# The join of two stages of a fused four-layer kernel re-ordered, and cosine matmuls in 64-row tiles

## The diff under test

In the attention, the cosine tiles shrink from 128 rows (72 used) to 64 rows with eight products of planes: the ninth, low plane by low plane, is left out. Keys 0 to 511 lie in rows 0 to 63 and keys 512 to 1023 in rows 64 to 127, so the two matmuls of a unit use different rows. The clearing of the tiles is gone, each half-pair is loaded by 12 transfers instead of 6, the loads of values and the stores of attention's output move from SyncE's queue to GpSimd's, and the weights of stage three are loaded ahead of the last pair instead of at the start.

At the join, the meeting between stages three and four is gone, and the order on each engine is new: only the first of the six up blocks of the last chunk's feed-forward stands ahead of the scan block's projections, and the rest follows them. In the scan block of the join, softplus and decay come ahead of the tanh of c on ScalarE, and a semaphore of its own (`act_c`) counts that tanh. The steps within stage four keep their order.

```diff
@@ load_f @@
-            for rep in range(3):
-                sp.dma_start(fq[hh][rep * 24:rep * 24 + 24, :],
-                             fq_planes[:, bass.ds(gh, 1), :, :].rearrange("l o d n -> l (o d) n")).then_inc(f_in[hh], 16)
-                sp.dma_start(fk[hh][rep * 24:rep * 24 + 24, :],
-                             fk_planes[rep, bass.ds(gh, 1), :, :].rearrange("o d n -> (o d) n").partition_broadcast(3)).then_inc(f_in[hh], 16)
+            for c in range(2):
+                for rep, n in enumerate((3, 3, 2)):
+                    at = 64 * c + rep * 24
+                    sp.dma_start(fq[hh][at:at + n * NQ, :],
+                                 fq_planes[0:n, bass.ds(gh, 1), :, :].rearrange("l o d n -> l (o d) n")).then_inc(f_in[hh], 16)
+                    sp.dma_start(fk[hh][at:at + n * NQ, :],
+                                 fk_planes[rep, bass.ds(gh, 1), :, c * 512:(c + 1) * 512].rearrange("o d n -> (o d) n").partition_broadcast(n)).then_inc(f_in[hh], 16)
@@ gpsimd @@
-            for a in fq + fk:
-                pool.memset(a, 0.0).then_inc(rows_cleared, 1)
...
+            load_v(0)
+            with pool.Fori(1, PAIRS) as g:
+                pool.wait_ge(pv_made, 4 + 4 * g)
+                load_v(g)
+                store_att(g - 1)
+            store_att(PAIRS - 1)
@@ sin_pe @@
-                            last = pe.matmul(bank(2 * (u % 2) + c), fq[hh][:, st * P:(st + 1) * P],
-                                             fk[hh][:, c * 512:(c + 1) * 512], start=True, stop=True)
+                            last = pe.matmul(bank(2 * (u % 2) + c), fq[hh][64 * c:64 * c + 64, st * P:(st + 1) * P],
+                                             fk[hh][64 * c:64 * c + 64, :], start=True, stop=True)
@@ gpsimd, the join @@
-            for r in range(2):
-                ffn_pool(B - 1, r)
-            pool.wait_ge(w5_in, W5_IN)
-            scan_pool_1(0, 0)
-            first_pool(0, 1)
-            scan_pool_2(0, 0)
-            meet(pool, 3)
+            ffn_pool(B - 1, 0)
+            pool.wait_ge(w5_in, W5_IN)
+            first_pool(0, 1)
+            scan_pool_1(0, 0)
+            scan_pool_2(0, 0)
+            ffn_pool(B - 1, 1)
@@ scalar, the join @@
-            ffn_act(B - 1, 1, 0, 1)
             act.wait_ge(w5_in, W5_IN)
             router_act()
-            ffn_act(B - 1, 1, 1, 2)
             turned_first_act(0, 0)
-            ffn_act(B - 1, 1, 2, 3)
+            ffn_act(B - 1, 1, 0, 1)
             padded_act(0, 0)
-            ffn_act(B - 1, 1, 3, HT)
             gated_act(0, 0)
             scan_act_1(0, 0)
-            scan_act_2(0, 0)
             steps_act(0, 0)
             rates_act()
             decay_act(0, 0)
-            meet(act, 3)
+            scan_act_2(0, 0)
+            ffn_act(B - 1, 1, 1, HT)
@@ vector, the join @@
-            ffn_dve(B - 1, 1, 0, HT)
+            def chain_dve():
+                scan_dve(0, 0)
+                states_dve(0, 0)
+                ffn_dve(B - 1, 1, 1, 3)
+                gate_dve(0, 0)
+
+            ffn_dve(B - 1, 1, 0, 1)
             conv_dve(0, 0)
+            first_dve(0, 1, before_last=chain_dve)
+            ffn_dve(B - 1, 1, 3, 5)
+            mix_dve(0, 0)
+            ffn_dve(B - 1, 1, 5, HT)
             out_dve(B - 1, 1)
-            scan_dve(0, 0)
-            first_dve(0, 1)
-            states_dve(0, 0)
-            gate_dve(0, 0)
-            mix_dve(0, 0)
-            meet(dve, 3)
@@ tensor, the join @@
-            ffn_up(B - 1, 1, 0, 1)
             pe.wait_ge(w5_in, W5_IN)
             router_pe()
-            ffn_up(B - 1, 1, 1, 2)
+            pe.wait_ge(act_pre, now(5, 2 * B - 1, 5))
             pe.wait_ge(prep5_act, 1)
             turn_first_pe(0, 0)
-            ffn_up(B - 1, 1, 2, 3)
+            ffn_up(B - 1, 1, 0, 1)
             inner_pe(0, 0)
-            ffn_up(B - 1, 1, 3, HT)
-            ffn_down(B - 1, 1, 0, TPC)
             gates_pe(0, 0)
             scan_pe_1(0, 0)
             scan_pe_2(0, 0)
+            ffn_up(B - 1, 1, 1, 5)
             mix_pe(0, 0)
-            meet(pe, 3)
+            ffn_up(B - 1, 1, 5, HT)
+            ffn_down(B - 1, 1, 0, TPC)
```

More of the change, by code:

```diff
@@ L143, in build_program @@
         fq = [take(S // 2).bitcast(BF16) for _ in range(2)]
-        fk = [take(S // 2).bitcast(BF16) for _ in range(2)]
+        fk = [take(S // 4).bitcast(BF16) for _ in range(2)]
         qs = [take(S).bitcast(BF16).rearrange("p (a n) -> p a n", a=2) for _ in range(2)]
@@ L156, in build_program @@
         share = take(S)
+        o += S // 2
         prefetched = o
@@ L333, in build_program @@
         act_a = sem("act_a")
+        act_c = sem("act_c")
         act_b = sem("act_b")
@@ L385, in build_program @@
         stage = sem("stage")
-        rows_cleared = sem("rows_cleared")
         score_made = sem("score_made")
@@ L438, in load_c @@
                 sp.dma_start(dst, src).then_inc(c_in[hh], 16)
-        F_IN, C_IN = 6 * 16, 8 * 16
+        F_IN, C_IN = 12 * 16, 8 * 16
         @block.sync
@@ L510, in _, with pair_sp @@
                     load_norms(0, hh)
[L512 to L519, removed]
+            def pair_sp(g, last=False):
                 for hh in range(2):
@@ L528, in pair_sp @@
                             load_norms(g + 1, hh)
-                if not first:
-                    sp.wait_ge(pv_made, 4 + 4 * g)
-                    load_v(g)
                 for hh in range(2):
@@ L536, in pair_sp @@
                         load_c(sp, g + 1, hh)
-                if not first:
-                    store_att(g - 1)
-            sp.wait_ge(rows_cleared, 4)
             for hh in range(2):
@@ L544, in _ @@
                 load_c(sp, 0, hh)
-            load_v(0)
+            pair_sp(0)
+            with sp.Fori(1, PAIRS - 1) as g:
+                pair_sp(g)
             for dst, src in ((w1, rows(t["L0_attn_W1"])), (w2, rows(t["L0_attn_W2"])), (wm, rows(t["L0_attn_Wm"])),
@@ L554, in _ @@
                 sp.dma_start(wqoT[:, k, NQ:NQ + 1], t["L0_attn_bqo"][k * P:(k + 1) * P].unsqueeze(1)).then_inc(w3_in, 16)
-            pair_sp(0, first=True)
-            with sp.Fori(1, PAIRS - 1) as g:
-                pair_sp(g)
             pair_sp(PAIRS - 1, last=True)
-            store_att(PAIRS - 1)
-            sp.wait_ge(att_out, 16 * (PAIRS + 1))
+            sp.wait_ge(att_out, 16 * PAIRS)
             meet(sp, 2)
@@ L623, in _ @@
             sp.wait_ge(zero_in, 16 * (E + 1))
-            meet(sp, 3)
             def keep(i, r):
@@ L640, in _ @@
             sp.wait_ge(x3_out, 32 * (B + 1))
-            meet(sp, 4)
+            meet(sp, 3)
             ew = lambda w, e, k: w[bass.ds(e, 1)].rearrange("o (k p) n -> p (o k) n", p=P)
@@ L671, in _ @@
             sp.wait_ge(fin_out, 16 * (TILES // TPC))
-            meet(sp, 5)
+            meet(sp, 4)
         @block.gpsimd
@@ L692, in _, with load_v, store_att @@
                                    pattern=[[-1, HD]], channel_multiplier=1).then_inc(fold_made, 1)
+            def load_v(g):
+                pool.dma_start(v_pair, v_pairs[bass.ds(g, 1)].rearrange("o (t p) d -> p (o t) d", p=P)).then_inc(v_in, 16)
+            def store_att(g):
+                pool.wait_ge(att_made, 2 + 2 * g + 2)
+                pool.dma_start(att_pairs[bass.ds(g, 1)].rearrange("o (t p) d -> p (o t) d", p=P), att_s).then_inc(att_out, 16)
+            load_v(0)
[4 more added lines that the diff above has]
+            store_att(PAIRS - 1)
             meet(pool, 2)
@@ L761, in scan_pool_1 @@
                 n = 2 * i + r
-                pool.wait_ge(act_a, now(15, n, 9))
+                pool.wait_ge(act_a, now(13, n, 9))
                 pool.wait_ge(dve_a, now(15, n, 6))
@@ L774, in scan_pool_2 @@
                     pool.wait_ge(dve_a, now(15, n, 10 + k))
-                    pool.wait_ge(act_a, now(15, n, 14 + k))
+                    pool.wait_ge(act_c, now(2, n, 1 + k))
                     pool.tensor_tensor(ct[:, k], ct[:, k], state[:, k], ALU.mult).then_inc(pool_a, 1)
@@ L808, in _ @@
             pool.memset(xpad[:, :, S + 1:S + 2], 0.0).then_inc(prep5, 1)
-            for r in range(2):
-                ffn_pool(B - 1, r)
-            pool.wait_ge(w5_in, W5_IN)
-            scan_pool_1(0, 0)
-            first_pool(0, 1)
-            scan_pool_2(0, 0)
-            meet(pool, 3)
+            ffn_pool(B - 1, 0)
[4 more added lines that the diff above has]
+            ffn_pool(B - 1, 1)
+            pool.wait_ge(dve_out, now(5, 2 * B - 1, 5))
+            for r in range(2):
+                pool.wait_ge(x_out[r], 16 * (B + 1))
+            pool.wait_ge(zero_in, 16 * (E + 1))
             pool.iota(x_token.bitcast(I32), [[P, TILES]], base=0, channel_multiplier=1).then_inc(const6, 1)
@@ L830, in _ @@
             step4_pool(B // 2 - 1, 1, scan=False, first=False)
-            meet(pool, 4)
+            meet(pool, 3)
             for k in range(2):
@@ L848, in _ @@
```

(64 more changed lines are left out.)

## What the kernel has to compute

```python
# layer 1: attention whose scores mix a cosine and a dot product
qq, kq = Q @ Wc2q, K @ Wc2q                      # 8 features a head, 8 heads of 32
fid = (qq . kq) / max(|qq| |kq|, 1e-8)
qw = fid * (1 + 0.1 * sin(pi * fid))
probs = softmax(0.5 * qw + 0.5 * (Q . K) / sqrt(32))
attn = (probs @ V) @ Wo                          # then norm, small FF, norm
# layer 2: silu(x @ wg.T) * (x @ wu.T) @ wd.T    # hidden 768, weights int / 127
# layer 3: norm, in_W, a 3-tap convolution over time, then
dt = softplus(mixed @ dt_W); bt = tanh(mixed @ b_W); ct = tanh(mixed @ c_W)
state = exp(dt * a) * state + dt * bt * mixed    # a scan over 1024 steps
y = (ct * state + d_skip * mixed) * sigmoid(gate)
x2 = x + y @ out_W;  x3 = x2 + gelu(norm(x2) @ f1_W) @ f2_W
# layer 4: top-2 of 8 experts, capacity 1024, hidden 512
```

## Baseline

| | |
|---|---|
| median of 3 runs | 2219.12 us |
| the profiled execution | 2223.14 us, span 2221.4 us |
| TensorE busy | 1825.9 us, 82% of the span |
| VectorE busy | 1415.4 us, 64% |
| ScalarE busy | 1114.5 us, 50% |
| GpSimd busy | 313.3 us, 14% |
| chain that ended last | PE 42%, issue 21%, DVE 16%, ACT 10%, POOL 5% |
| bytes moved | 149.47 MB, mean 67 GB/s |

### Its profile

The page is one execution under the profiler, slowest core; times in us unless marked ns, Lnnn a source line. Parts: engine busy times, 40 slices in busy tenths (PEclk is TensorE's granted clock), DMA queues, the critical chain, the costliest instruction groups (busy, mean ns, idle before and its releaser), DMA issues.

```text
span 2221.4 us, 29474 instructions
## 1 busy us (share of the span) xinstructions
PE 1825.9 (82%) x8694; PEld 1065.1 (48%) x8787; DVE 1415.4 (64%) x2541; ACT 1114.5 (50%) x1619; POOL 313.3 (14%) x224
## 2 busy tenths in 40 slices
PE   7974799999999999998589999893888785639883
PEld 5651345555555555554455556552454544425551
DVE  4875688888888888885357667734475646211113
ACT  3554799999999999996111111122414140111113
POOL 0000000000000000000112111103332635322232
PEclk9985999999999999999689999996999797859997
DMA  4653321112111111110700110100010201023345
GB/s 123 179 144 89 100 70 60 58 59 65 64 61 64 61 64 62 65 61 15 214 19 24 43 47 9 48 19 0 19 38 22 75 17 55 27 94 96 96 100 165
DMA packets 184124, 149.47 MB, mean 67 GB/s; under 512 B 89415, under 2 KB 155839, under 8 KB 184068
## 3 DMA queue, kind: packets, MB, share of 16 engines
q1 hardware_dynamic: 175716, 140.15, 20.5%
q0 software_dynamic: 7680, 8.56, 2.0%
q10 hardware_dynamic: 672, 0.07, 0.0%
HBM read 94.44 MB, written 54.44 MB: 67 GB/s over the span
## 4 chain that ended last, share of the span: by engine, by line
PE 42%; issue 21%; DVE 16%; ACT 10%; POOL 5%; SPq 4%; DMA 1%; DVEq 1%; ACTq 0%; POOLq 0%
PE banks L1913 8%; PE banks L2243 5%; PE banks L1858 5%; PE banks L2077 5%; DVE arena L1369 4%; PE banks L1871 4%; ACT arena L958 3%; PE banks L1893 3%; DVE arena L1385 3%; PE banks L2249 2%; DVE arena L1459 2%; ACT arena L937 1%; PE banks L1882 1%; PE banks L2130 1%; POOL x_by_expert L748 1%
## 5 line engine op out<-in xcount | busy, mean ns | idle before, releaser
L1369 DVE SCALAR_TENSOR_TENSOR arena<-arena,banks 128x1024 f32<-128x1024 f32 x256 | 310.1, 1219 | 70.4 <-ACT arena L958 59.7
L1385 DVE CUSTOM_DVE_ANT_0 arena<-arena,banks 128x1024 f32<-128x1024 f32 x256 | 306.7, 1218 | 24.1 <-PE banks L1913 8.5
L972 ACT ACTIVATE arena<-arena 128x1024 f32<-128x1024 f32 x256 | 291.9, 1144 | 21.3 <-DVE arena L1385 19.6
L958 ACT ACTIVATE arena<-banks 128x1024 f32<-128x1024 f32 x256 | 261.5, 1028 | 51.0 <-PE banks L1893 37.6
L1858 PEld LDWEIGHTS banks<-arena 128*128 128x128 f32 x2048 | 231.7, 141 | 91.1 <-issue 64.3
L1858 PE MATMUL banks<-arena 128*128 128x128 f32 x2048 | 270.6, 275 | 3.5 <-ACT arena L937 1.3
L1913 PE MATMUL banks<-arena 128*128 128x512 bf16 x977 | 248.7, 383 | 27.6 <-DVE arena L1385 12.5
L2077 PE MATMUL banks<-arena 128*128 128x512 f32 x448 | 208.0, 625 | 24.1 <-ACT arena L1077 7.2
L937 ACT ACTIVATE arena<-banks 128x512 f32<-128x512 f32 x336 | 191.5, 599 | 12.5 <-PE banks L1858 12.5
L1893 PE MATMUL banks<-arena 128*128 128x512 bf16 x466 | 150.7, 399 | 49.8 <-DVE arena L1369 23.6
L2021 PE MATMUL banks<-arena 128*128 128x512 f32 x384 | 172.9, 600 | 3.4 <-ACT arena L1030 3.4
(11 more groups left out here) (226 smaller groups left out, 2521.0 us busy)
## 6 DMA issues: line engine op xcount, KB each, us to landing
arena<-in_L_attn_x SPq DMA_DIRECT2D x16, 512.0 KB, 4.8
arena<-q_planes SPq DMA_DIRECT2D x64, 128.0 KB
arena<-k_planes SPq DMA_DIRECT2D x64, 128.0 KB
q_planes<-arena SPq DMA_DIRECT2D x16, 384.0 KB, 3.1
k_planes<-arena SPq DMA_DIRECT2D x16, 384.0 KB, 4.3
arena<-q_planes SPq DMA_DIRECT2D x32, 192.0 KB
arena<-k_planes SPq DMA_DIRECT2D x32, 192.0 KB
arena<-fq_planes SPq DMA_DIRECT2D x96, 48.0 KB
```

The costliest lines, as they stand in the source:

```text
L958: act.activation(sn[u % 2], bank(2 * (u % 2), 2), ACT.Sin, scale=SIN_SCALE).then_inc(sin_made, 1)
L972: act.activation(logits[:, u, :], logits[:, u, :], ACT.Exp, scale=-1.0, bias=nmax[:, u:u + 1], accum_out=rsum[:, u:u + 1]).then_inc(exp_ma ...
L1369: dve.scalar_tensor_tensor(out=logits[:, u, :], in0=sn[u % 2], scalar=10.0, in1=bank(2 * (u % 2), 2), op0=ALU.add, op1=ALU.mult).then_inc( ...
L1385: dve.tensor_tensor_reduce(out=logits[:, u, :], in0=logits[:, u, :], in1=bank(2 * (u % 2), 2), scale=1.0, scalar=3.0e38, op0=ALU.add, op1= ...
```

## Forecast, written ahead of the run

The prediction took TensorE and ScalarE to bind the attention together, and TensorE's feed-forward work to delay the scan chain at the join. It summed 2219 - 14 (attention) - 26 (join and clock) = 2179 us, range 2163 to 2200.

## Measured

Run time went down by 1.4%.

The changed kernel took 2190.99 us (median of 5 runs, 2181.61 to 2193.99) beside 2217.73 us before (now the median of five): a ratio of 0.9856, with a 95% interval from 0.9833 to 0.988, so 1.4% faster. The profiled execution was the shortest of the five.

A forecast was written before the change was run, and what follows sets the result against it.

The forecast's parts named there:

- 3.5 us less TensorE time a sine phase, 0.9 us of it won, 14 us in all: Attention: overlapping cosine matmuls cut a unit from 0.60 to about 0.38 us; 0.9 us a phase won over 16 pairs.
- the queue of SyncE still fits, and the start gains nothing: Attention: twelve more loads per pair, some 9 us, fit a period of 50; twelve loads replace six plus 3.6 us of memsets.
- the join 24 us earlier, and 2 us from the clock: Join of stages three and four: net 24 us earlier, plus 2 us from stage four's first projections, 26 in the sum.
- 30 and 10 to 15: Join: about 30 us off the scan chain from moved feed-forward work, 10 to 15 more from reordered steps and statistics.
- some 21: Join, mix to stage four: last up block (3.5), down (10.6) and out part (7) return on VectorE's way.
- putting the steps ahead of c's tanh: Join's scan chain: this order, together with the statistics outside the chain, takes some 10 to 15 us more off.
- The statistics: Join: statistics placed outside the scan chain, sharing the 10 to 15 us with the steps ahead of c's tanh.
- the moved feed-forward work: Join: five up blocks and the down part moved behind the c projection take about 30 us off the scan chain.
- a better clock: Stage four's first projections, 15.70 us instead of 14 after an idle stretch at clock 0.53: 2 us more gained.
- The way to the other side: Attention: values loaded by GpSimd's queue come 4 us late in each of 16 pairs, eating both gains: about 2235 us.

The follow-up runs named there:

- a second set of runs: The changed kernel run again, unaltered, beside the kernel before: median 2191.97 us, ratio 0.9849.

## Afterwards

### Why the prediction was right, and where its steps missed

The forecast was 2179 us (2163 to 2200), faster. Measured were 2190.99 us against 2217.73, 26.7 us less where 40 less were forecast (2192 against 2225 in a second set of runs). Direction and range held. The sum was half as large again as the gain of the first set, and a fifth larger than that of the second.

**The main cause.** Two changes of about equal worth make the kernel faster, and part of the second is given back. The attention takes 15.4 us less (880.9 to 865.5 us in the profiles). The re-ordered join takes 19.8 us less (116.3 to 96.5 us), of which 3 to 6 us are lost again in stage four. With the old join put back under the new attention the kernel lost 15.6 us (2207.54 against 2191.97 us); with the attention's cosine matmuls forced into the same rows it lost 28.0 us (2219.93 us); with stage three's weights loaded early again it lost 18.0 us (2209.97 us). Each of these alone takes away about half of the gain or more, so none of them carries it by itself. The three losses do not add up to the gain, as the kernel with the cosines in the same rows keeps the price of the new tiles and loses what pays for it.

**Step: 3.5 us less TensorE time a sine phase, 0.9 us of it won, 14 us in all.** The overlap is real (0.60 to 0.39 us a unit), and the time won was near the forecast: 0.79 us a phase (27.41 to 26.62 us), 11 us over the 14 phases in steady state. But TensorE's busy time in a phase fell by 1.3 us (25.59 to 24.26), not 3.5. The missing term is the price of another tile shape among full-row transposes. With 64-row tiles and no overlap the phase was 28.53 us, 1.12 longer than with 128-row tiles. Overlap then gives 1.91 back. The 0.9 us came out near partly by luck: the saving behind it was nearly three times too large, it was capped at ScalarE's 1.6 us of idle time, and for 0.9 below that cap the forecast gave no working. The page "TensorEngine Tiling (Array Packing)" of the Trainium skill says, under Key Properties, that a change of tiling mode drains TensorE; by that rule, each unit pays at both sides. The trace agrees: 0.15 us more from transposes to cosines (0.87 to 1.02 us) and 0.30 us more from cosines to the next weight load (0.23 to 0.53), where full-row weights start up to 0.38 us ahead of the cosines' end and weights of another shape at most 0.08.

**Step: the queue of SyncE still fits, and the start gains nothing.** This left out two terms of the attention's start, 13.3 us won and 7 to 8 us lost, so that the attention came out near its forecast for other reasons than those given. Loading stage three's weights first held SyncE's queue from 210.8 to 237.3 us before, so the second pair's cosine tiles came late and its sine phase took 39.6 us. With the loads moved to the last pair, that phase takes 26.4 us, 13.3 less. Against it, the first exp phase grew from 26.2 to 33.3 us in the first profile and 34.5 in the second, 7 to 8 us more. TensorE waits 8.3 us there for the first pair's dot-product tiles, which SyncE's queue has issued at 218.5 us instead of 208.3. The twelve loads a half-pair stand ahead of them in that queue; that these are the delay is read from the order of the queue and was not tried alone. With the weights put back early, the attention took 884.6 us, 3.7 more than before in spite of the faster sine phases. In the steady part the queue did fit, as forecast.

**Step: the join 24 us earlier, and 2 us from the clock.** The stretch fell by 19.8 us, not 24. Its two sides are near the forecast: counted from the start of the join (ScalarE's last copy of a turned chunk in stage three), the mix, where VectorE adds the scan block's output projection, began at 70.5 us instead of 112.5, 42.0 us earlier where 30 and 10 to 15 were forecast, and 22.1 us of it came back between the mix and stage four (25.9 us instead of 3.8) where some 21 were forecast. These terms of the forecast give 19 to 24 us, and it took the upper end. Mis-sized is one part: putting the steps ahead of c's tanh was to bring, together with the statistics, 10 to 15 us. With the tanh first again the stretch grew by only 3.2 us and the time by 0.5 us (2192.52 us; 2.9 us by the ratio to the kernel before), less than the spread. The statistics and the moved feed-forward work were not separated. With the steps ahead of c's tanh the softplus came 6.9 us earlier, but its sum on VectorE then ran beside a GpSimd addition and took 5.27 us instead of 2.29. The page "SBUF — State Buffer" of the Trainium skill calls the port pair of VectorE and GpSimd, under Terms, an exclusive lock on which the loser waits in full; the trace agrees: the addition still had 3.1 us to run when the sum came up, and the sum took 3.0 us more than alone.

**The miss that cost most: what comes back in stage four.** The forecast took the join's gain as final and added 2 us for a better clock. The projections did return to 14.00 us from 15.70. But TensorE, now ahead of VectorE, then waited 8.2 us for the second block's turn, its granted clock behind the wait was 0.50, and the next 64 matmuls took 29.92 us where 27.70 is their time at full clock. With the meeting put back behind the new join, the join was as short (96.7 us) and the kernel took 2183.74 us, 8.2 us less than without (7 us by the ratios to the kernel before, as the two were measured on different chips). So dropping the meeting cost time here: eight of nine executions without it took 2188.31 to 2193.99 us, one 2181.61, and all four with it 2180.88 to 2184.64. Of the 7.8 us by which stage four and the experts are shorter with it, 2.2 are seen directly, at the end of those 64 matmuls against the first statistics, and 4.0 by the second block's projections. The rest goes with a higher granted clock in the steps after them (0.78, 0.96 and 0.91 in three windows against 0.72, 0.91 and 0.83), and its cause stays open: one execution without the meeting had the same 8.2 us wait and the same 29.9 us, and yet took only 664.1 us for stage four and the experts, where four others took 671.3 to 671.5.

**The way to the other side.** Values loaded by GpSimd's queue might have come late for each sine phase. In steady state no wait for them shows: among the waits of 400 to 800 us none ends with that load, whose issue takes GpSimd 0.88 us. The price forecast for this way was also added up wrongly: 4 us in each of 16 pairs on top of 2179 is 2243 us, not 2235.

### What to carry to other kernels

Price a smaller matmul tile by the shapes of its neighbours: overlap of two 64-row matmuls saved 0.21 us a unit here, and the changes of tile shape took more than half of it back. Before crediting a gain to arithmetic, look at what a serial load queue holds up at the start: moving loads that nobody needed yet was worth 18 us in the changed kernel. And when an engine is let run ahead, look at where it will wait next. Here the kernel was 7 to 8 us faster with a meeting that put the wait ahead of 32 matmuls than with the wait ahead of 64. Profile more than one execution before a few microseconds are put down to a cause: the first one of the changed kernel was 10 us shorter than most.

### What was not expected of the hardware

- Two matmuls in disjoint 64-row halves took 0.39 us together, one pair in the same rows 0.60 us, and the same-row 64-row tiles were slower in their setting than 128-row ones: a sine phase of 28.53 us against 27.41.
- Putting a meeting of five engines in, with 9.1 us of waiting on TensorE, made the kernel 8.2 us faster by the medians, 7 us by the ratios to the kernel before.
- Four profiled executions of different kernels with the same stage four agreed on its length to 0.2 us (671.3 to 671.5 with the experts), and a fifth took 664.1.
- A VectorE instruction on two SBUF operands took 5.27 us instead of 2.29 beside a GpSimd addition.
- Of the changed kernel nine executions lay between 2181.61 and 2193.99 us. The shortest had the same attention and join to within 0.6 us and a higher granted clock on average, 0.931 against 0.925.
